# Moving the sums of the measurement weights from before attn 0 to after it

## The edit

Units 8 and 9 get one place in `R3` for their raw weights and one for their results, which the two units use in turn. SyncE loads unit 8 when the last projection of attn 0 is done (its tile's matmuls are complete, so `R3[0:4096]` is no longer read), and unit 9 when unit 8's sums are made; the stores are issued after the weight loads with index 5 and 8. VectorE makes unit 8's sums behind the additions of attn 0, and unit 9's behind the first half of the split for batch tile 1. The wait for the stores moves from VectorE's first `inter` to ScalarE's first `supT`, which writes into `R3`.

```diff
@@ -247,7 +247,7 @@
 
     sums_at = {}
     for u, st in enumerate([("M", 0, 0, 1), ("M", 0, 0, 3), ("M", 0, 1, 0), ("M", 0, 1, 2), ("M", 0, 1, 3),
-                            ("qk", 0, 1, 0), ("qk", 1, 1, 0), ("qk", 1, 1, 1)]):
+                            ("qk", 0, 1, 0), ("qk", 1, 1, 0), ("qk", 1, 1, 1), ("attn", 0), ("split", 1, 0)]):
         sums_at[st] = u
     FIRST_SUMS = 5
 
@@ -335,11 +335,11 @@
         raw = [[later[0], later[1]], [R3[:, 10240:12288], R3[:, 12288:14336]]]
         dwt = [[later[2][:, 0:1024], later[3][:, 0:1024]], [R3[:, 14336:15360], R3[:, 15360:16384]]]
 
-        raw += [[R1[:, 10240:12288]], [None, R1[:, 6144:8192]]]
-        dwt += [[R1[:, 8192:9216], R1[:, 9216:10240]], [R1[:, 10240:11264], R1[:, 11264:12288]]]
+        raw.append([R3[:, 2048:4096]] * 2)
+        dwt.append([R3[:, 0:1024], R3[:, 1024:2048]])
 
         def sums_place(u):
-            return 0 if u < FIRST_SUMS else 1 if u < 8 else u - 6
+            return 0 if u < FIRST_SUMS else 1 if u < 8 else 2
 
 
         A = R1[:, 0:6144].rearrange("p (r k q) -> p r k q", r=3, k=KD)
@@ -532,6 +532,10 @@
                 if u == FIRST_SUMS:
 
                     full(sp, ("M", 1, 1, 3, 1))
+                if u == 8:
+                    full(sp, last_projection(0))
+                if u == 9:
+                    sp.wait_ge(sem("sum_ready"), 18)
                 dst = raw[sums_place(u)][j].rearrange("p (r f) -> p r f", r=2)
                 if u < 8:
                     sp.dma_start(dst, wint[:, u // 4, u // 2 % 2, :, u % 2, :]).then_inc(sem(f"raw{j}"), 16)
@@ -592,10 +596,11 @@
             sums_out(sp, 8)
             for n, (piece, place, free) in enumerate(wloads):
                 if n == WSLOTS:
-
                     to_add(8)
+                if n == WSLOTS + 2:
+                    added_up(8)
                     to_add(9)
-                    added_up(8)
+                if n == WSLOTS + 5:
                     added_up(9)
                 if n == 2:
                     last_out(sp)
@@ -1086,6 +1091,9 @@
                     (u,) = a
                     bt, ec = unit_part(u)
                     full(act, ("supT", u))
+                    if u == 0:
+
+                        sums_out(act, 10)
                     act.activation(S(bt)[:, :, 2 * ec:2 * ec + 2, :], bank(("supT", u)).rearrange("p (r j b) -> p r j b", r=2, j=2), ACT.Copy).then_inc(sem("st_ready"), 1)
                 if s == "norm":
                     (bt,) = a
@@ -1139,12 +1147,9 @@
                 dve.wait_ge(sem(f"raw{j}"), 16 * (u // 2 + 1) + (16 if u >= 8 else 0))
                 first, second = raw[at][j][:, 0:1024], raw[at][j][:, 1024:2048]
                 for k, op in enumerate((ALU.subtract, ALU.add)):
-                    if u and u < 9:
+                    if u:
 
                         dve.wait_ge(sem(f"dw_out{k}"), 16 * u)
-                    if u == 9 and k == 0:
-
-                        dve.wait_ge(sem("sum_ready"), 18)
                     if u >= 8 and k:
 
                         dve.scalar_tensor_tensor(dwt[at][k], first, -1.0, second, ALU.mult, ALU.subtract).then_inc(sem("sum_ready"), 1)
@@ -1353,17 +1358,18 @@
                     cs = split_chunks(*a)
                     dve.wait_ge(sem("mx_hi_ready"), 2 * bt + j + 1)
                     dve.tensor_tensor(MXlo[bt][:, cs], MXf[bt][:, cs], MXhi[:, cs], ALU.subtract).then_inc(sem("mx_lo_ready"), 1)
+                    if st in sums_at:
+                        add_up(sums_at[st])
                 if s == "attn":
                     (bt,) = a
-                    if bt == 0:
-                        add_up(8)
-                        add_up(9)
                     for j in range(2):
 
                         read_of(dve, ("attn", bt, 2 * j + 1, 0))
                         read_of(dve, ("attn", bt, 2 * j + 1, 1))
                         two_ = slice(2 * j, 2 * j + 2)
                         dve.tensor_tensor(A[:, 2, two_, :], A[:, 0, two_, :], A[:, 1, two_, :], ALU.add).then_inc(sem("as_ready"), 1)
+                    if st in sums_at:
+                        add_up(sums_at[st])
                 if s == "combine":
                     (bt,) = a
                     read_of(dve, ("meas", bt, 2))
@@ -1377,9 +1383,6 @@
                         u = unit_of(bt, ec)
                         if u >= 2:
                             full(dve, ("supT", u - 2))
-                        elif st == ("inter", 0, *quarter(0)[0]):
-
-                            sums_out(dve, 10)
                         R, I = (RIs[u % 2][:, r, 2 * np_:2 * np_ + 2, :].rearrange("p n e -> p (n e)") for r in range(2))
                     else:
                         key = ("meas", *a)
```

## The program it belongs to

```
x: (512, 256); strength: (512, 4, 4); N = 4, D = 512, H = 8, HD = 64
# two encoders: h = gelu(LN(x W1^T + b1)); sr, si = (h W2^T + b2) as (512, 4, 512)
qr, kr, vr = heads(sr Wq_r^T + b), ...      # and qi, ki, vi from si
ar = qr.kr + qi.ki;  ai = qi.kr - qr.ki;  w = softmax(sqrt(ar^2 + ai^2 + 1e-8) / 8)
attn_r = (w vr) Wo_r^T + bo_r;  attn_i = (w vi) Wo_i^T + bo_i
R = attn_r int_Wr - attn_i int_Wi;  I = attn_r int_Wi + attn_i int_Wr      # per n
f = cos(arctan2(Ii Rj - Ri Ij, Ri Rj + Ii Ij)) * strength[..., None]
sup_r, sup_i = sum over i, j of f * (R_j, I_j), divided by their common norm
mr = sup_r meas_Mr^T - sup_i meas_Mi^T;  mi = sup_r meas_Mi^T + sup_i meas_Mr^T
out = gelu(LN(sqrt(mr^2 + mi^2) post_W^T + post_b))
```

## Where the time went without the edit

| | |
|---|---|
| median of 3 runs (lowest, highest) | 692.84 us (691.27, 693.74) |
| profiled execution: time, span | 692.84 us, 691.0 us |
| TensorE busy, instructions | 665.2 us (96%), 4424 |
| VectorE busy | 441.3 us (64%) |
| ScalarE busy | 264.4 us (38%) |
| GpSimd busy | 137.5 us (20%) |
| mean granted TensorE clock | 0.993 |
| HBM read, written | 79.98 MB, 22.04 MB |

### Profiler output for the unedited kernel

The page is one execution under the profiler, slowest core; times in us unless marked ns, Lnnn a source line. Parts: engine busy times, 40 slices in busy tenths (PEclk is TensorE's granted clock), DMA queues, the critical chain, the costliest instruction groups (busy, mean ns, idle before and its releaser), DMA issues.

```text
span 691.0 us, 10503 instructions
## 1 busy us (share of the span) xinstructions
PE 665.2 (96%) x4424; PEld 559.0 (81%) x4424; DVE 441.3 (64%) x614; ACT 264.4 (38%) x369; POOL 137.5 (20%) x94
## 2 busy tenths in 40 slices
PE   7899999999999999999899999999999999999994
PEld 6588887887888878788898888888888888899861
DVE  4963343364114274757590649997999889699876
ACT  3551020211225465554662242534343362323435
POOL 1532031023116858562411000000000000000000
PEclk9999999999999999999999999999999999999998
DMA  7456325572013217693019861195028304870001
GB/s 275 154 221 237 122 121 218 208 263 103 0 35 123 88 62 198 144 210 122 32 63 388 316 246 55 54 339 216 0 68 297 122 1 150 300 327 1 1 1 61
DMA packets 20991, 102.70 MB, mean 149 GB/s; under 512 B 2496, under 2 KB 2752, under 8 KB 14032
## 3 DMA queue, kind: packets, MB, share of 16 engines
q1 hardware_dynamic: 17472, 89.95, 38.0%
q10 hardware_dynamic: 3472, 12.08, 4.5%
HBM read 79.98 MB, written 22.04 MB: 148 GB/s over the span
## 4 chain that ended last, share of the span: by engine, by line
PE 82%; DVE 8%; POOL 4%; ACT 2%; issue 2%; DMA 1%; SPq 0%; ACTq 0%; DVEq 0%
PE bank L629 46%; PE bank L822 24%; PE bank L845 6%; PE bank L760 3%; POOL sq L1538 2%; POOL sq L1535 2%; DVE R L1203 1%; DMA ring<-in_wv 1%; DVE R L1346 1%; DVE R L1165 1%; DVE R_split L1350 1%; PE bank L706 1%; DVE R L1281 1%; PE bank L862 0%; PE bank L854 0%
## 5 line engine op out<-in xcount | busy, mean ns | idle before, releaser
L629 PE MATMUL bank<-R_split 128*128 128x512 f32 x1136 | 273.0, 392 | 1.2 <-DVE R_split L1350 1.0
L629 PEld LDWEIGHTS bank<-R_split 128*128 128x128 f32 x1136 | 213.3, 189 | 48.4 <-issue 2.5
L822 PE MATMUL bank<-R 128*128 128x256 f32 x768 | 166.9, 379 | 0.0
L822 PEld LDWEIGHTS bank<-R 128*128 128x128 f32 x768 | 145.4, 190 | 19.6
L629 PE MATMUL bank<-R_split,ring_split 128*128 128x512 f32 x400 | 103.3, 392 | 0.0
L629 PEld LDWEIGHTS bank<-R_split,ring_split 128*128 128x128 f32 x400 | 74.9, 188 | 15.8 <-issue 0.2
L1515 POOL TENSOR_TENSOR R_split<-ring,R_split 128x1024 fp32r<-128x1024 f32 x17 | 43.5, 2587 | 120.9 <-ACT R_split L892 106.5
L1266 DVE COPY R<-bank 128x512 f32<-128x512 f32 x16 | 11.1, 692 | 62.0 <-PE bank L629 59.8
L845 PE MATMUL bank<-R,ring 128*128 128x128 f32 x384 | 43.4, 275 | 0.8 <-ACT R L1089 0.8
L845 PEld LDWEIGHTS bank<-R,ring 128*128 128x128 f32 x384 | 43.2, 192 | 1.1 <-issue 1.0
L1084 ACT ACTIVATE R<-R,stc 128x256 f32<-128x256 f32 x32 | 16.6, 590 | 63.1 <-DVE R L1425 63.1
(11 more groups left out here) (147 smaller groups left out, 751.4 us busy)
## 6 DMA issues: line engine op xcount, KB each, us to landing
R<-weight_sums SPq DMA_DIRECT2D x23, 1024.0 KB, 5.2
R<-in_wint SPq DMA_DIRECT2D x21, 1024.0 KB, 5.2
weight_sums<-R SPq DMA_DIRECT2D x20, 512.0 KB, 2.8
values<-R ACTq DMA_DIRECT2D x16, 512.0 KB, 2.6
R<-values SPq DMA_DIRECT2D x8, 1024.0 KB, 14.8
ring<-in_wv SPq DMA_DIRECT2D x2, 1024.0 KB, 6.7
ring<-in_w2i SPq DMA_DIRECT2D x2, 1024.0 KB, 7.3
ring<-in_wk SPq DMA_DIRECT2D x2, 1024.0 KB, 7.0
```

The costliest lines, as they stand in the source:

```text
L629: mm = pe.matmul(dst, lhs[x], rhs[y], start=start and n == 0, stop=stop and n == 2)
L822: mm = pe.matmul(bank(key)[:, n * EC:(n + 1) * EC], A[:, q, k, at:at + P], wp_[place][:, n, k, :], start=k == 0 and n == 0, stop=k == KD - ...
```

## A guess before measuring

The prediction took TensorE to set the time where the change acts; VectorE's saved wait, ScalarE's new wait and the moved transfers each added 0 us, a sum of 0 us, giving 692.9 us, range 691.0 to 695.6 us.

## Measured

Run time went up by 0.65%.

The changed kernel takes 697.52 us (median of 7 runs, 694.75 to 699.69) beside 692.84 us before (median of 7, 690.99 to 693.74). The ratio is 1.0065, with a 95% interval of 1.0040 to 1.0091: slower by 4.5 us (2.8 to 6.3). The profiled execution took 697.11 us with a span of 695.3 us, 4.3 us more than the span before.

What follows compares the result with a forecast made beforehand.

Steps and rivals of the forecast that it cites:

- TensorE bounds this part, and VectorE's saved wait is worth nothing: Attn 0 through attn 1: TensorE runs without gap; VectorE's 18.02 us idle wait hides behind attn 0, so 0 us gained.
- VectorE's moved work and ScalarE's new wait cost nothing: Sums moved into VectorE's idle times, 2.4 us each; ScalarE's wait at supT 0, after 445 us, long met: 0 us.
- both pairs fall into gaps of VectorE: First pair in idle 6.19 us ahead of 393.41 us, second in idle 6.27 us ahead of 403.60 us.
- 6.3 MB at 349 GB/s are through at about 402 us, just in time, so TensorE's wait is 0 us: From 382.2 us to the seventh weight load's landing: two reads, one pair of stores, three loads, 18 us plus latency.
- the term put at 0: TensorE's wait for weight loads among the moved reads and stores, claimed to be 0 us.
- The 2 us of latency: Seventh weight load: some 2 us, the forecaster's estimate, added to about 400.3 us, giving 402 us.
- the need at 402.97 us: When TensorE needs the seventh weight load; landing at about 402 us was to leave about 1 us to spare.
- a chance of 0.18 for slower: Whole kernel: chance given to a time slower by over 0.3%; within 0.3% got 0.76, faster 0.06.
- The strongest way to the other side: Reads and stores delay the seventh and tenth weight loads; TensorE waits about 1.5 us at each, kernel takes 695.9 us.

## Afterwards

### Why the prediction was wrong

**The main cause of the measured outcome.** Stores and reads for the sums stand in front of the weight load that the seventh of batch tile 0's twelve `inter` products needs. That load was issued at 392.6 us before and after; it took 4.8 us to land before the change and 12.7 us after it. TensorE, which had not paused between attn 0 and the end of attn 1, stood still for 2.43 us and then ran its next products partly at the lower clock, 1.80 us more. Together that is 4.23 us of the 4.3 us by which the span grew. With 15/16 of unit 9's read left out and all else as changed, the ratio to before fell from 1.0065 to 1.0015; with 15/16 of unit 8's stores left out, to 1.0010, both with intervals that hold 1. In four profiles with these transfers ahead of the load (two of the changed kernel, one with the smaller read, one with a read in longer rows) the pause, of 0.55 to 5.34 us, ended within 0.15 us after that load landed.

**TensorE bounds this part, and VectorE's saved wait is worth nothing: right.** VectorE's idle wait of 18.02 us in front of the first sums lay behind attn 0, which took 22.06 us before and after. Without that wait attn 0 ended no sooner.

**VectorE's moved work and ScalarE's new wait cost nothing: right, though not for the reason given.** The sums took 1.23 and 1.22 us each as before, and the two kernels with fewer bytes, which kept all of this order, came out at 1.0015 and 1.0010 of the time before. The forecast had both pairs fall into gaps of VectorE. The first did (388.04 us). The second was to be done before 403.60 us and started at 402.81, because its reads landed late; it put off VectorE's next step by 1.5 us, to 405.09 us, which cost nothing while TensorE stood still anyway.

**6.3 MB at 349 GB/s are through at about 402 us, just in time, so TensorE's wait is 0 us: this step failed.** The forecast divided the bytes issued from 382.2 us up to the seventh load by the rate of the same stretch before (18 us), and added 2 us. The load landed at 405.3 us, 23.1 us after 382.2, and the term put at 0 measured 2.43 us of pause and 1.80 us of low clock.
- The rate. From 382.2 to 405.3 us the transfers moved 6.97 MB, which is 302 GB/s and not 349; for 6.3 MB that is 2.8 us more. The 349 GB/s were those of a stretch that began with stores on their way: 398 GB/s from 382 to 386 us. After the change nothing was on its way at 382 us, and the first four microseconds moved 151 GB/s. Later the rate dropped again, to 174 GB/s from 396 to 398 us, with the engines busy.
- The order. The forecast let the seventh load end when the bytes issued up to it were through. Two later loads shared the time: 0.7 MB of the 6.97 were theirs, which is 2.3 us at 302 GB/s.
- The 2 us of latency. Rate and order alone give 18 + 2.8 + 2.3 = 23.1 us; no run shows a further 2 us as a term of its own. The Trainium skill, page DMA: Bandwidth & Descriptors, section Anatomy of one DMA — SWDGE (gpsimd) path, gives a transfer issued by GpSimd a fixed cost of about 2.0 us besides its bytes, most of it at the end, until the last byte is confirmed. These transfers are issued by SyncE, and no run here tests that split.

Part of the low rate belongs to the stores. With 15/16 of a pair of stores left out the load landed 3.7 us sooner, with as much of a pair of reads left out 1.9 us sooner, in one profile each. From 396 to 398 us the transfers moved 174 GB/s in the changed kernel and 383 without those stores. Alone they weren't slow: before the change, from 382 to 384 us, stores were all that was on its way, and they moved at 412 GB/s. The 349 GB/s came from a stretch with stores alone first and loads after them, and were too high for the two mixed.

The forecast had put the need at 402.97 us and the margin at about 1 us, on an estimate whose error was 3.3 us; a chance of 0.18 for slower was too small for that.

**The strongest way to the other side was named, but mis-sized.** It said two waits of 1.5 us each, at the seventh and tenth loads, and 695.9 us. The chain shows one wait, of 2.43 us, at the seventh load and none at the tenth, and the forecast left out the clock: for about 3.5 us from the end of the pause on the granted clock was 0.50, which is 1.2 GHz, and the six products took 22.52 us instead of 20.72. The Trainium skill, page TensorE: Matmul & The Clock Gate, section Part 1: The HAM clock gate (the "warmup" mystery), knows just these two levels, the lower one reached by idleness and left by activity. By that rule a pause can cost a slow stretch besides its own length; the traces agree in four profiles (1.80, 1.92, 1.91 and 3.29 us behind pauses of 2.43, 3.49, 3.70 and 5.34 us). Behind pauses of 0.37 and 0.55 us the clock stayed at 1.00. So it did in the profile of the kernel before with a wait of 2.05 us added in front of the seventh product, where 0.24 us more were lost behind it. The measured time of that kernel was 3.3 us (1.9 to 4.6) above before, so whether some of its executions met the low clock is open.

**What stays open:** why stores among loads lower the rate, and whether a megabyte read in longer rows, over 64 partitions at a time, holds the seventh load back for longer (15.6 us in its one profile, with a time of 1.0068 to 1.0145 of the time before). With all of the same work kept, but unit 8's stores and unit 9's read and stores issued behind the weight loads of batch tile 0, those twelve products ran in one piece (41.44 us). But a pause of 3.70 us appeared in the next batch tile, where unit 9's stores put off a read of 2 MB, and the time was 1.0069 of the time before; so no kernel with all of the change's work and no pause at all was measured.

### What to carry to other kernels

Here TensorE used 1 MB of weights every 3.45 us, about 304 GB/s, and transfers moved into such a stretch were not free, although their bytes seemed to fit at the average rate. To forecast such a move, take the rate from a stretch that starts as the new one will and mixes loads and stores as it will, let later loads share it, and compare the landing with the need. If the margin is smaller than the error of such an estimate (3.3 us here), give the pause a large chance. A pause cost its length, and where it was 2.43 us or longer a stretch at half clock as well, 1.8 to 3.3 us here.

### What the runs showed of the hardware

A small transfer issued behind large ones landed no sooner than they did. With the read of unit 9 cut to 32 KB a transfer, it still took 8.5 to 8.9 us to land, and the stores ahead of it 8.9:

```profile
R<-in_mr SPq DMA_DIRECT2D x1, 32.0 KB, 8.9
R<-in_mi SPq DMA_DIRECT2D x1, 32.0 KB, 8.5
```

A busy share of the DMA engines near 1 is no full rate: in the changed kernel it was 1.03 at 304 GB/s (396 to 402 us) and 1.01 at 425 GB/s (402.2 to 405.4 us). The Trainium skill, page DMA: Bandwidth & Descriptors, section Specifications, puts the ceiling of the fabric at 435 GB/s; the 425 GB/s agree with that.
